# Matrix balancing on small tiles: multiply, reduce and reciprocal against scans over pairs of columns with copied sums

**Trace summary.** One profiled execution on the slowest core, in us unless ns is written; L12 is line 12 of the kernel. 1 busy time (PEld: TensorE's weight loads), 2 busy tenths in 40 slices (PEclk: granted clock), 3 DMA queues, 4 the chain that ended last, 5 costly groups with the idle time before them and its releaser, 6 DMA issues. The chain is left out here.

```text
span 608.0 us, 6788 instructions; the slowest of 8 cores (597.5 to 608.0 us)
## 1 busy us (share of the span) xinstructions
PE 472.5 (78%) x1984; PEld 312.6 (51%) x1984; DVE 513.9 (85%) x1142; ACT 355.9 (59%) x590; POOL 419.6 (69%) x189
## 2 busy tenths in 40 slices
PE   2489999998599977994898996787969999440037
PEld 0367778875466655652555653345434458430026
DVE  4788774543999999988899999999997976799996
ACT  2323333336889899789887898898753432520003
POOL 0636786313999999995898997998898630199500
PEclk9999999998799998997999997999997888565558
DMA  7999522102553452287358688676445310000001
GB/s 220 335 328 295 168 82 101 38 1 54 156 91 93 94 108 65 84 226 209 80 154 214 159 239 175 193 185 174 94 106 129 111 36 0 1 1 1 1 2 69
DMA packets 25624, 74.02 MB, mean 122 GB/s; under 512 B 4067, under 2 KB 4707, under 8 KB 24564
## 3 DMA queue, kind: packets, MB, share of 16 engines
q1 hardware_dynamic: 25588, 73.59, 45.0%
HBM read 72.50 MB, written 1.08 MB: 121 GB/s over the span
## 5 line engine op out<-in xcount | busy, mean ns | idle before, releaser
L1132 POOL TENSOR_TENSOR vy<-u_sb,bbc 128x1024 f32<-128x1024 f32 x128 | 301.2, 2390 | 53.0 <-DVE hring L1291 26.0
L1291 DVE TENSOR_TENSOR_SCAN hring<-bank_pair,vy 128x512 f32<-128x512 f32 x256 | 291.0, 1200 | 14.2 <-ACT bank_pair L924 7.3
L924 ACT ACTIVATE bank_pair<-dt_sb,alog 128x512 f32<-128x512 f32 x256 | 176.1, 689 | 56.2 <-DVE hring L1291 54.5
L588 PE MATMUL bank<-tmp,idn 128*128 128x512 f32 x220 | 109.3, 621 | 2.9 <-DVE zth L1308 2.2
L574 PE MATMUL bank<-idn,hring 128*128 128x128 f32 x512 | 73.0, 289 | 46.0 <-DVE hring L1291 45.9
L574 PEld LDWEIGHTS bank<-idn,hring 128*128 128x128 f32 x512 | 60.5, 147 | 80.3 <-DVE hring L1291 73.6
L462 PE MATMUL bank<-hT_part,w_parts 128*128 128x512 f32 x384 | 93.5, 399 | 5.1 <-POOL hT_part L1074 4.2
L462 PEld LDWEIGHTS bank<-hT_part,w_parts 128*128 128x128 f32 x384 | 72.3, 191 | 23.4 <-POOL hT_part L1074 5.8
L884 ACT ACTIVATE tmp<-bank,ccm 128x512 f32<-128x512 f32 x110 | 74.2, 675 | 3.5 <-PE bank L574 3.5
L1067 POOL TENSOR_TENSOR w_parts<-wring,w_parts 128x1024 fp32r<-128x1024 f32 x16 | 39.3, 2465 | 28.0 <-ACT w_parts L783 18.5
L588 PEld LDWEIGHTS bank<-tmp,idn 128*128 128x128 f32 x220 | 39.5, 200 | 32.5 <-issue 26.5
(11 more groups left out here) (197 smaller groups left out, 606.7 us busy)
## 6 DMA issues: line engine op xcount, KB each, us to landing
wring<-in_w_in SPq DMA_DIRECT2D x32, 512.0 KB, 3.8
wring<-in_w_mod SPq DMA_DIRECT2D x32, 512.0 KB, 6.1
bbc<-b_rows SPq DMA_DIRECT2D x63, 256.0 KB, 5.8
dt_sb<-in_w_mod_cols SPq DMA_DIRECT2D x8, 1024.0 KB, 14.8
wring<-in_w_out SPq DMA_DIRECT2D x14, 512.0 KB, 4.7
vy<-in_x SPq DMA_DIRECT2D x4, 512.0 KB, 7.4
u_sb<-in_x SPq DMA_DIRECT2D x1, 1024.0 KB, 14.4
xc_sb<-in_w_out SPq DMA_DIRECT2D x2, 512.0 KB, 9.5
```

The source lines that it names most:

```text
L588: pe.matmul(ps[2 + tt][:], idn[:], weighed(step, tt), start=(n == 0), stop=(n == N - 1 or step == PE_SUMS - 1)).then_inc(s["acc_done"], 1)
L924: act.activation(ps[6 + i % 2][:], dt_sb[:, kt, :], ACT.Exp, scale=alog[:, kt, n:n + 1]).then_inc(s["da_ready"], 1)
L1132: pool.tensor_tensor(vy[:, i % VR:i % VR + 2], u_sb[:, kt % UR:kt % UR + 2], b, ALU.mult).then_inc(s["v_ready"], 1)
L1291: dve.tensor_tensor_scan(hring[:, i % HR], ps[6 + i % 2][:], vslot(i), 0.0, ALU.mult, ALU.add).then_inc(s["scan_done"], 1)
```

**Old kernel.**

| | before |
|---|---|
| median of 3 runs | 609.97 us (607.91 to 622.08) |
| the profiled execution's own time | 609.79 us |
| its span (slowest core, core 4) | 608.0 us |
| VectorE busy | 513.9 us, 85% |
| GpSimd busy | 419.6 us, 69% |
| ScalarE busy | 355.9 us, 59% |
| TensorE matmul busy | 472.5 us, 78% |

**Computes.**

```python
def sinkhorn_log(logits, num_iters=50, tau=0.1):
    Z = logits / tau
    def step(carry, _):
        u, v = carry
        u = -logsumexp(Z + v[..., None, :], axis=-1)
        v = -logsumexp(Z + u[..., :, None], axis=-2)
        return ((u, v), None)
    (u, v), _ = lax.scan(step, (u0, v0), None, length=num_iters)
    return exp(Z + u[..., :, None] + v[..., None, :])

H_res = (1 - g) * I + g * sinkhorn_log(H_res_logits)
H_pre, H_post = softmax(H_pre_logits), softmax(H_post_logits)
x_pre = einsum('btnc,btn->btc', x_streams, H_pre)
y = x_pre @ W_branch
out = einsum('btij,btjc->btic', H_res, x_streams) + einsum('btc,btn->btnc', y, H_post)
x = x + gb * out
```

**Change tried.** In place of a product and a sum, one scan (state = factor * state + kernel) goes over pairs of elements. The kernel array, in PSUM, holds (0, K) pairs; the factor array, in SBUF, holds (copied sum, reciprocal of the neighbour's sum) pairs; so the last element of each group of 8 is the sum over 4. A round is, for each of its two sides: a scan over 32 elements for each token tile, then for each token tile a reciprocal (3 columns, repeated over 4 groups: 12 elements) and a copy of the sums (16 elements), both into the factor array. A second array keeps K transposed, made by ScalarE. The eight diagonals for `H_pre` and the scaling by `H_post` go from ScalarE to GpSimd.

```diff
+        PAIRS = 2 * MT * S * S
+        kernels = [ps[6 + i][:, PAIRS:2 * PAIRS] for i in range(2)]
+        sums = [xc_sb[:, 11, PAIRS * i:PAIRS * (i + 1)] for i in range(2)]
+        factors = [xc_sb[:, 11, PAIRS * (2 + i):PAIRS * (3 + i)] for i in range(2)]
...
+        ends = [t.rearrange("p (q i x) -> p q i x", q=MT, i=S)[:, :, :, 2 * S - 1] for t in sums]
+        def factor_view(side):
+            return factors[side].rearrange("p (q o j e) -> p q o j e", q=MT, o=S, j=S)
+        def ends_of(side, a, n):
+            return ends[side][:, a:a + 1, 0:n].to_broadcast([P, S, n])
...
             # ScalarE
-                for tt in range(MT):
-                    for j in range(S):
-                        ins = act.activation(diag[:, S * tt + j, :], idn[:], ACT.Copy, scale=Hall[...])
-                    ins.then_inc(s["pre_diag"], 1)
...
-                    for i in range(S):
-                        w = S * S + S + i
-                        ins = act.activation(yp[:, tt, i * C:(i + 1) * C], ps[2 + tt][:, 0:C], ACT.Copy, scale=Hall[:, tt, w:w + 1])
-                    ins.then_inc(s["y_scaled"], 1)
+            def take_branch(tt):
+                act.wait_ge(s["branch_mm"], tt + 1)
+                act.activation(branch_sb[:, tt], ps[2 + tt][:, 0:C], ACT.Copy).then_inc(s["branch_ev"], 1)
+            def copies(r):
+                act.activation(col_values, Zv, ACT.Exp).then_inc(s["kernel_turned"], 1)
...
             # GpSimd
+            pool.wait_ge(s["ask"], PRE_ASK)
+            for tt in range(MT):
+                for j in range(S):
+                    ins = pool.tensor_scalar(diag[:, S * tt + j, :], idn[:], Hall[:, tt, S * S + j:S * S + j + 1], None, ALU.mult)
+                ins.then_inc(s["pre_diag"], 1)
...
-                pool.wait_ge(s["y_scaled"], tt + 1)
+                pool.wait_ge(s["branch_ev"], tt + 1)
+                for i in range(S):
+                    w, cols = S * S + S + i, slice(i * C, (i + 1) * C)
+                    ins = pool.tensor_scalar(yp[:, tt, cols], branch_sb[:, tt], Hall[:, tt, w:w + 1], None, ALU.mult)
...
             # VectorE
-                steps = [lambda a: tt_i(Th[a], Kh[a], vh[a], ALU.mult),
-                         lambda a: red_j(Sh[a], Th[a], ALU.add),
-                         lambda a: dve.reciprocal(uh[a], Sh[a]),
-                         lambda a: tt_j(Th[a], Kh[a], uh[a], ALU.mult),
-                         lambda a: red_i(Sh[a], Th[a], ALU.add),
-                         lambda a: dve.reciprocal(vh[a], Sh[a])]
-                for k, step in enumerate(steps):
-                    for a in range(2):
-                        dve.wait_ge(s["dve_own"], own.n - 1)
+            def chain(side, a):
+                half = slice(PAIRS // 2 * a, PAIRS // 2 * (a + 1))
+                return dve.tensor_tensor_scan(sums[side][:, half], factors[1 - side][:, half], kernels[side][:, half], 0.0, ALU.mult, ALU.add)
+            def balance(first, last):
+                for side in range(2):
+                    for a in range(2):
+                        dve.wait_ge(s["dve_own"], own.n - 2 * (1 - a))
...
+                        ins = chain(side, a)
...
+                    for a in range(2):
+                        dve.wait_ge(s["chain_done"], chained[0] - 1 + a)
+                        own.mark(dve.reciprocal(factor_view(side)[:, a, :, 1:S, 1], ends_of(side, a, S - 1)))
+                        own.mark(dve.tensor_copy(factor_view(side)[:, a, :, :, 0], ends_of(side, a, S)))
```

More of the change, by code:

```diff
@@ L70 @@
 BALANCE_ASK = 7
+PRE_ASK = 3
 WARM = (0, 12)
@@ L222, in build @@
             xres_in ga_ready gb_ready var2_ready rstd2_ready h2_done ssq2_done h2_turned h2_ev logit_mm logit_ev ask answer
-            pre_diag pre_turned pre_ev branch_mm y_scaled x1_done mix_diag mix_mm out_ready out_st ccb_done
-            act_own pool_own dve_own corner_done dt_read parts_ready part_copied sum_mm near_end hc_ready acc_done y_copied mean_ready t_done side_in wo_high wo_split z_high z_low sb_mm sb_ev w_high w_split hT_high hT_split""".split()
+            pre_diag pre_turned pre_ev branch_mm branch_ev x1_done mix_diag mix_mm out_ready out_st ccb_done
+            act_own pool_own dve_own corner_done dt_read parts_ready part_copied sum_mm near_end hc_ready acc_done y_copied mean_ready chain_done kernel_turned t_done side_in wo_high wo_split z_high z_low sb_mm sb_ev w_high w_split hT_high hT_split""".split()
         s = {n: ctx.enter_context(nc.semaphore(n)) for n in names}
@@ L300, in build @@
         preT = dt_sb[:, 12].rearrange("p (q c) -> p q c", q=MT)
+        branch_sb = dt_sb[:, 13].rearrange("p (q c) -> p q c", q=MT)
         sq_out = hring[:, 0:2].rearrange("p a t -> p (a t)")
@@ L308, in build @@
         Kb, Zb = (ps[6 + i][:, 0:MT * S * S] for i in range(2))
+        PAIRS = 2 * MT * S * S
+        kernels = [ps[6 + i][:, PAIRS:2 * PAIRS] for i in range(2)]
+        sums = [xc_sb[:, 11, PAIRS * i:PAIRS * (i + 1)] for i in range(2)]
+        factors = [xc_sb[:, 11, PAIRS * (2 + i):PAIRS * (3 + i)] for i in range(2)]
+        row_values = kernels[0].rearrange("p (q i j e) -> p q i j e", q=MT, i=S, j=S)[:, :, :, :, 1]
+        col_values = kernels[1].rearrange("p (q j i e) -> p q i j e", q=MT, i=S, j=S)[:, :, :, :, 1]
+        ends = [t.rearrange("p (q i x) -> p q i x", q=MT, i=S)[:, :, :, 2 * S - 1] for t in sums]
[3 more added lines that the diff above has]
+            return ends[side][:, a:a + 1, 0:n].to_broadcast([P, S, n])
         Ub, Vb, Mb, Sb_, ub, vb, lnu, lnv = (xc_sb[:, 9, 8 * i:8 * i + MT * S] for i in range(8))
@@ L1021, in _ @@
                 second_squares(tt)
+            Zv = Zb.rearrange("p (q i j) -> p q i j", q=MT, i=S)
             requests = [[(rs1, rs0, ACT.Ln, 1.0), (rs1, rs1, ACT.Exp, -0.5)], [(Eb, Pb, ACT.Exp, 1.0)],
                         [(Tb, Kb, ACT.Exp, 1.0)], [(Sb_, Sb_, ACT.Ln, 1.0)],
-                        [(Tb, Kb, ACT.Exp, 1.0)], [(Sb_, Sb_, ACT.Ln, 1.0)], [(Kb, Zb, ACT.Exp, 1.0)]]
-            requests += [[(lnu, ub, ACT.Ln, 1.0), (lnv, vb, ACT.Ln, 1.0)], [(Kb, Zb, ACT.Exp, 1.0)]] * 3
+                        [(Tb, Kb, ACT.Exp, 1.0)], [(Sb_, Sb_, ACT.Ln, 1.0)], [(row_values, Zv, ACT.Exp, 1.0)]]
@@ L1028, in _, with take_pre @@
+            lnuv = [t.rearrange("p (q i) -> p q i", q=MT) for t in (lnu, lnv)]
+            requests += [[(lnuv[0], ends[0], ACT.Ln, 1.0), (lnuv[1], ends[1], ACT.Ln, 1.0)], [(row_values, Zv, ACT.Exp, 1.0)]] * 3
             first_turn = 6
-            def branch():
-                for tt in range(MT):
-                    for j in range(S):
-                        ins = act.activation(diag[:, S * tt + j, :], idn[:], ACT.Copy, scale=Hall[:, tt, S * S + j:S * S + j + 1])
-                    ins.then_inc(s["pre_diag"], 1)
[L1036 to L1040, removed]
-                    for i in range(S):
-                        w = S * S + S + i
-                        ins = act.activation(yp[:, tt, i * C:(i + 1) * C], ps[2 + tt][:, 0:C], ACT.Copy, scale=Hall[:, tt, w:w + 1])
-                    ins.then_inc(s["y_scaled"], 1)
+            def take_pre(tt):
+                act.wait_ge(s["pre_turned"], tt + 1)
+                act.activation(preT[:, tt], ps[4 + tt][:, 0:C], ACT.Copy).then_inc(s["pre_ev"], 1)
@@ new lines, in take_branch @@
+            def take_branch(tt):
[3 more added lines that the diff above has]
+                act.activation(col_values, Zv, ACT.Exp).then_inc(s["kernel_turned"], 1)
+                if r == 0:
+                    for tt in range(MT):
+                        take_pre(tt)
+                    for tt in range(MT):
+                        take_branch(tt)
@@ L1053, in _ @@
                         ins.then_inc(s["answer"], 1)
-                if k == first_turn:
-                    branch()
+                if k in (first_turn, first_turn + 2, first_turn + 4):
+                    copies((k - first_turn) // 2)
             act.wait_ge(s["ask"], len(requests) + 1)
@@ L1147, in _ @@
             for tt in range(MT):
-                pool.wait_ge(s["y_scaled"], tt + 1)
+                pool.wait_ge(s["branch_ev"], tt + 1)
+                for i in range(S):
+                    w, cols = S * S + S + i, slice(i * C, (i + 1) * C)
+                    ins = pool.tensor_scalar(yp[:, tt, cols], branch_sb[:, tt], Hall[:, tt, w:w + 1], None, ALU.mult)
+                own.link(ins)
                 own.link(pool.tensor_tensor(yp[:, tt], yp[:, tt], rows[:, 3], ALU.mult))
@@ L1444, in red_i @@
                 return dve.tensor_reduce(flat(dst), a.rearrange("p (q i j) -> p q j i", i=S, j=S), AX, op)
+            for k in kernels:
+                own.mark(dve.memset(k[:, 0:PAIRS:2], 0.0))
+            for f in factors:
+                own.mark(dve.memset(f[:, 1:PAIRS:2 * S], 0.0))
             dve.wait_ge(s["ffn_in"], 16 * 3)
@@ L1477, in _ @@
             ask(tt_i(Zb, Zb, Vb, ALU.add))
[L1479 to L1485, removed]
```

(46 more changed lines are left out.)

**Effect.** The kernel now needs 4.6% more time.

| | before | after |
|---|---|---|
| median | 609.97 us (607.91 to 622.08, 5 runs) | 637.25 us (637.04 to 647.77, 5 runs) |
| ratio to before | | 1.0456, 95% interval 1.0418 to 1.0493: slower |
| profiled execution, slowest core's span | 608.0 us | 635.2 us |
| balancing, start of the rounds to the last logarithm | 529.5 to 594.2: 64.8 us | 530.0 to 621.9: 91.9 us |

The account below looks back on a forecast made before the run. VectorE's balancing was taken as the bound: 6 to 15 rounds by 580 us, then 34 to 43 at 1.36 us plus refreshes, ending 34 to 46 us later than 594 us; forecast 647 us, range 617 to 662 us.

Parts of the forecast that it names:

- VectorE's balancing alone bounds this stretch: From 529.4 to 594.2 us: VectorE's 49 rounds set the time, 1.26 us each; GpSimd beside it has some 20 us slack.
- A copy is held to the end of the running GpSimd instruction, one copy for each: VectorE's copies in balancing: each waits for GpSimd's running instruction, 2.3 us for most; a round has four copies.
- 6 to 15 rounds are through by 580 us: Balancing beside GpSimd's 25 instructions: held copies let VectorE finish only 6 to 15 of 49 rounds by about 580 us.
- the small weight of GpSimd's one-input instructions: Balancing beside GpSimd: more than 6 to 15 rounds by 580 us if its one-input instructions hold nothing; no size given.
- A round is 1.36 us when nothing holds it, about 5 us more in all: Unheld balancing round on VectorE: four scans at 0.14 us and eight reciprocals or copies at 0.10 us, 1.36 us.
- the copy's price of 0.10 us: VectorE's copy of the sums in a round: estimated at 0.10 us of engine time when nothing holds it.
- A reciprocal, priced at 0.10 us: VectorE's reciprocal in a round: estimated at 0.10 us of engine time when nothing holds it.
- the scan's 0.14 us: VectorE's scan of 32 elements in a round: 0.14 us, scaled from 1200 ns for 512, plus a start.
- ScalarE's freed work is off the path: Work taken from ScalarE: it was off the path; no time was given for it.

**Why the forecast of a slower kernel held, and what in it was mis-sized.**

The kernel became slower, 637.25 against 609.97 us, because VectorE's new small copies from SBUF to SBUF are held by GpSimd's instructions: running beside GpSimd costs 33.4 us, nearly all of it in held copies, less 6.3 us that the new form saves. That is shown from four sides. With the copy written as a one-element reduction the kernel took 608.14 us; with the copy's source moved to PSUM, 608.6 us; with GpSimd's work put behind the balancing, the balancing fell from 91.9 to 58.5 us (the kernel took 652.57 us, as GpSimd's work then came after it); and two such copies a round added to the old kernel made it 634.23 us.

- "VectorE's balancing alone bounds this stretch": right. The balancing grew by 27.1 us and the slowest core's span by 27.2 us.
- "A copy is held to the end of the running GpSimd instruction, one copy for each": right for two-input GpSimd instructions that follow each other at once. Three times, where there was a gap of 0.1 us before one, a second copy of 0.11 us went through at its start. The hold was inferred from one tensor_scalar on 3 columns that took 0.60 us in place of 0.22 us in an early stage. In the balancing, copies of 16 elements took 1.96 to 2.24 us in place of 0.11 us and ended with GpSimd's instructions.
- "6 to 15 rounds are through by 580 us": 15 were through at 580 us and the 16th at 581.95 us, at the upper end of the range. What carried it there is the small weight of GpSimd's one-input instructions, which the forecast allowed for only in brackets. Of the 61 copies that started before GpSimd was done, 44 started beside its one-input instructions (some 18 us in all) and 17 beside its 14 two-input ones (some 33 us). "One copy for each" did not hold for the one-input ones.
- "A round is 1.36 us when nothing holds it, about 5 us more in all": wrong in sign. It is 1.13 us, 6.3 us less in all. The term that failed is the copy's price of 0.10 us: the trace has 0.02 us from a copy's start to the next instruction's, 0.32 us less a round for four copies. A reciprocal, priced at 0.10 us, takes 0.13 us to the copy's start, which gives 0.12 us of that back; the scan's 0.14 us was right (two in 0.27 us). For the 33 rounds that were left when GpSimd was done, 0.23 us too much each is 33 x 0.23 = 7.6 us of the 10 us by which the forecast of 647 us was too high.
- "ScalarE's freed work is off the path": nothing measured speaks against it. With the work given back to ScalarE the ratio to before was 1.040 (1.032 to 1.048), against 1.046 (1.042 to 1.049).

The Trainium skill, "SBUF — State Buffer", Who interferes with whom, says that a VectorE instruction in a two-port mode, such as a copy can take, and GpSimd exclude each other at a pair of SBUF ports that they share, and that a tensor_reduce on this chip never contends; "VectorE: DVE Perf Modes", What auto-detection actually checks, asks for source and destination in SBUF for that mode. The runs agree with both, as far as durations show it: reductions at 107 to 118 ns, copies from PSUM at 110 to 115 ns, copies from SBUF up to 2244 ns.

The gain that the scans promised was small: with the copy as a reduction, which nothing held, the balancing was 4.1 us shorter than before (60.7 against 64.8 us) and the kernel's ratio to before 0.9962 (0.9929 to 0.9995). The other 2.2 us up to the 6.3 us are mostly two tensor_tensor instructions between the rounds, which GpSimd held for some 1.9 us.

**What to carry to other kernels.**

Before putting a one-input SBUF-to-SBUF copy (or a tensor_scalar, as the one of 3 columns that took 0.60 in place of 0.22 us) into a serial chain on VectorE, look at what GpSimd does in the same stretch: each such instruction can wait for one whole two-input GpSimd instruction, here up to 2.24 us for a copy of 0.11 us. If both must run, take the source from PSUM or write it as a reduction; both brought 637 us back to 608 us. The sign in a profile is a group whose mean (298 ns) is far over its median (114 ns), on an engine that shows no idle time.

**What the runs showed of the hardware that was not expected.**

- GpSimd's one-input instructions held a VectorE copy only in part. During a tensor_scalar of 128x1024 from 531.76 to 535.40 us in the changed kernel, copies took 0.72 us near its start and 1.01 us at its end; between 532.9 and 534.4 us they went through at 0.11 us:

```profile
532.11 0.72 DVE L1540 COPY xc_sb<-xc_sb 128x16 f32<-128x16 f32 x1
...
533.29 0.11 DVE L1540 COPY xc_sb<-xc_sb 128x16 f32<-128x16 f32 x1
...
534.42 1.01 DVE L1540 COPY xc_sb<-xc_sb 128x16 f32<-128x16 f32 x1
...
531.76 3.64 POOL L1130 TENSOR_SCALAR u_sb<-dt_sb 128x1024 f32<-128x1024 f32 x1
```

  The Trainium skill, "SBUF — State Buffer", Who interferes with whom, says that whoever issues first has the shared pair of ports for the whole instruction. Here the measurement says otherwise for a one-input GpSimd instruction, and agrees for the two-input ones. Why the one-input ones let copies through was not tried.
- A VectorE tensor_tensor with both inputs in SBUF is held too. In the kernel with the reduction, one of 8 elements, usually 0.17 us, took 1.84 us and ended at 552.10 us, where GpSimd's second instruction of the row of four from 547.43 us ended (547.43 + 2 x 2.31 = 552.05). With the copy's source in PSUM the same instruction took 1.57 us:

```profile
550.26 1.84 DVE L1557 TENSOR_TENSOR xc_sb<-xc_sb 128x8 f32<-128x8 f32 x1 [0.53 <-ACT xc_sb L1072]
```

- The held copies did not slow GpSimd in turn: the row of four multiplications took 9.23 us beside the old rounds and 9.23 us beside the held copies.
